# Attention scores in two fp32r parts, with even and odd heads on the two halves of TensorE's rows

### What does this kernel compute?

```python
x = x + 0.5 * moe(layernorm(x));  x = x + ssm(layernorm(x))
x = x + 0.5 * moe(layernorm(x));  x = x + 0.5 * mlp(layernorm(x))
x = x + attn(layernorm(x));       x = x + 0.5 * mlp(layernorm(x))

def attn(x):                                   # S = 2048, 16 heads, d_k = 8
    q, k, v = rope(heads(x @ Wq.T)), rope(heads(x @ Wk.T)), heads(x @ Wv.T)
    scores = einsum('bhqd,bhkd->bhqk', q, k) / sqrt(8)
    scores = where(causal, scores, -inf)
    ctx = einsum('bhqk,bhkd->bhqd', softmax(scores), v)
    return merge(ctx) @ Wo.T
```

### What does the change do?

q and k are split into two fp32r parts instead of three bf16 parts: four pairs of parts, 32 rows, one row of zeros (against ones) and two rows of maxima, 35 rows in all. Even heads lie on partitions 0 to 34 and odd heads on 64 to 98, so that their products use different halves of TensorE's rows. The mask is two products of 64 rows each, on the half of the head that it belongs to. The plan models each half as a resource of its own, and asks for maxima in pairs of an even and an odd head. The values, the reductions and the exponentials are as before.

```diff
-PARTS = 3
-PAIRS = [(a, b) for a in range(PARTS) for b in range(PARTS)]
-KR = len(PAIRS) * DK
+PARTS = 2
+ROWS = P // 2
+KR = PARTS * PARTS * DK
+KQ = KR + 1
 MR = 2
+KS = KQ + MR
...
+def row_half(key):
+    return key[2] % 2 if key[0] == "max" else key[3] % 2 if key[0] == "score" else None
...
                 for i in sorted(can[engine]):
+                    half = row_half(key) if engine == PE else None
+                    if half is not None and self.half_free[half] > now:
+                        continue
...
+                    if engine == PE and half is None and max(self.half_free) > now:
+                        break
...
     if stage == "max":
-        return [(PE, 4 + 0.42 * n + (59 if k == s // NG else 0), [(SPQ, ("loadq", s)), (SPQ, ("loadk", k)), *behind]),
+        return [(PE, 6, [(SPQ, ("loadq", s)), (SPQ, ("loadk", k)), (SPQ, ("ones", k)), (GPS, ("zeros", 2 * (s % QS) // QS)), *behind], 4 + 0.43 * n + (120 if k == s // NG else 0)),
...
     if stage == "score":
-        return [(PE, 4 + 0.42 * n + (59 if k >= TPC * c else 0), [(GPS, ("rows", s)), *behind] + [(SPQ, ("ones", q)) for q in range(c + 1)]),
+        return [(PE, 6, [(GPS, ("rows", s)), *behind], 4 + 0.43 * n + (120 if k >= TPC * c else 0)),
...
-        for hh in range(G):
+        for hh in range(0, G, 2):
             for t in range(TPC):
                 for k in range(s // NG + 1):
-                    yield pending + [("max", (s, hh, t, k), (MAXES,))]
+                    for odd in range(2):
+                        yield pending + [("max", (s, hh + odd, t, k), (MAXES,))]
...
-        ks_early = sb("ks_early", [KR + MR, NC // 2, NH, CH], BF16)
-        qs_early = sb("qs_early", [KR + MR, QS // 2, G, CH], BF16)
+        ks_early = sb("ks_early", [P, NC // 2, NH // 2, CH], F32R)
+        qs_early = sb("qs_early", [P, QS // 2, G // 2, CH], F32R)
...
-        mneg = sb("mneg", [P, 2, TPC, MR, G], BF16)
-        mrow = sb("mrow", [MR * G, 2, CH], BF16)
+        mneg = sb("mneg", [P, 2, TPC, 2, MR, G // 2], F32R)
+        mrow = sb("mrow", [MR * G, CH], F32R)
...
+        def head_rows(hh, n):
+            return slice(ROWS * (hh % 2), ROWS * (hh % 2) + n)
...
             def largest(s, hh, t, k):
-                i = e.matmul(psum[:, b, 0:n], qs[s % QS][0:KR, hh, tcol(t)], ks[k][0:KR, h, 0:n], start=True, stop=k != c)
+                i = e.matmul(psum[:, b, 0:n], qs[s % QS][rows, hp, tcol(t)], ks[k][rows, G // 2 * g + hp, 0:n], start=True, stop=k != c)
                 if k == c:
-                    i = e.matmul(psum[:, b, n - P:n], identb[:], mask_qk[:], start=False, stop=True)
+                    for j in range(2):
+                        i = e.matmul(psum[:, b, n - P:n], ident_half[head_rows(hh, ROWS), j, :], mask_qk[head_rows(hh, ROWS), j, :], start=False, stop=j == 1)
...
             def score(s, k, hh):
-                i = e.matmul(psum[:, b, lo:CH], ks[k // TPC][:, h, tcol(k % TPC)], qs[s % QS][:, hh, lo:CH], start=True, stop=not diag)
+                i = e.matmul(psum[:, b, lo:CH], ks[k // TPC][rows, G // 2 * g + hp, tcol(k % TPC)], qs[s % QS][rows, hp, lo:CH], start=True, stop=not diag)
                 if diag:
-                    i = e.matmul(psum[:, b, lo:lo + P], identb[:], mask_kq[:], start=False, stop=True)
+                    for j in range(2):
+                        i = e.matmul(psum[:, b, lo:lo + P], mask_qk[head_rows(hh, ROWS), j, :], ident_half[head_rows(hh, ROWS), j, :], start=False, stop=j == 1)
```

More of the change, by code:

```diff
@@ L63 @@
 FGS = 4
-LOADS = PARTS
+LOADS = 2 * PARTS
 Q = 4
@@ L130, in fill @@
     def fill(self, until):
-        gap = until - self.idle_at[PE]
+        gap = until - max(self.idle_at[PE], *self.half_free)
         count = int((gap - 150) * (1.0 if gap < 2000 else 0.7) / FILL)
@@ L194, in settle @@
                     self.idle_at[engine] = now + ns
+                    if half is not None:
+                        self.half_free[half] = now + ns + lag
                     end = now + ns + lag + HOP
@@ L207, in settle @@
             if not moved:
-                times = [t for t in [*self.idle_at.values(), *self.free_at] if now < t < math.inf] + [t for t, _ in events[:1]]
+                times = [t for t in [*self.idle_at.values(), *self.free_at, *self.half_free] if now < t < math.inf] + [t for t, _ in events[:1]]
                 assert times, [(e, [jobs[i][1] for i in sorted(can[e])][:4]) for e in ENGINES] + [jobs[k][:2] for k, n in waiting.items() if n][:20]
@@ L381, in late_jobs @@
                 (SCA, 640, [(GPS, key)] + ([(SPQ, ("rsplit", c - 1, what))] if c else []))]
-    if stage == "rest":
-        return [(GPS, 1300, [(SCA, ("rsum", *a))])]
     if stage == "rsplit":
-        return [(SCA, 640, [(GPS, ("rest", *a))]), (GPS, 1300, [(SCA, key)]), (SPQ, 400, [(GPS, key)], 3000)]
+        return [(GPS, 1300, [(SCA, ("rsum", *a))]), (SPQ, 400, [(GPS, key)], 3000)]
+    if stage == "zeros":
+        return [(GPS, 4500, [("phase", a[0])])]
     if stage == "loadk":
@@ L405, in late_jobs @@
         s, = a
-        return [(PE, 450, [(DVE, ("tops", s))]), (DVE, 450, [(PE, key)] + ([(GPS, ("rows", s - 2))] if s >= 2 else []), 0, [key + (0,)]),
+        return [(PE, 600, [(DVE, ("tops", s))]), (DVE, 690, [(PE, key)] + ([(GPS, ("rows", s - 1))] if s else []), 0, [key + (0,)]),
                 (GPS, 1100, [(DVE, key)], 2500)]
@@ L509, in prepare_steps @@
         steps += [one("proj2", what, 0, banks=(pool,)), one("proj2", what, 1, banks=(pool,)) + (one("rope") if what == 1 and c + 2 < NC else []),
-                  one("rsum", what), one("rest", what), one("rsplit", what) + (one("loadk") if what else [])]
+                  one("rsum", what), one("rsplit", what) + (one("loadk") if what else [])]
     return steps + [one("val", banks=(pool,))]
@@ L521, in max_steps @@
         n = 0
-        for hh in range(G):
+        for hh in range(0, G, 2):
             for t in range(TPC):
                 for k in range(s // NG + 1):
-                    yield pending + [("max", (s, hh, t, k), (MAXES,))]
-                    pending = [("rows", (s - 1,), (SIDE,))] if n == 1 and s else []
-                    n += 1
+                    for odd in range(2):
+                        yield pending + [("max", (s, hh + odd, t, k), (MAXES,))]
+                        pending = [("rows", (s - 1,), (SIDE,))] if n == 1 and s else []
+                        n += 1
         pending = [("tops", (s,), ())]
@@ L541, in make_plan @@
     plan.barrier(0)
+    plan.add("zeros", 0)
     top = max_steps()
@@ L628, in make_plan @@
     plan.barrier(1)
+    plan.add("zeros", 1)
     mlp = {c: iter(mlp_steps(1, c, ANY, (7,) if c < 2 else ANY)) for c in range(NC)}
@@ L679, in build @@
     place = plan.bank
-    part_rows = nc.dram_tensor("part_rows", [NC, 2, PARTS, DK, NH, CH], BF16, kind="Internal").ap()
+    part_rows = nc.dram_tensor("part_rows", [NC, 2, PARTS, 2, DK, NH // 2, CH], F32, kind="Internal").ap()
+    one_rows = nc.dram_tensor("one_rows", [1, NH // 2 * CH], F32, kind="Internal").ap()
     weight_rows = nc.dram_tensor("weight_rows", [P, NFW], F32, kind="Internal").ap()
@@ L717, in build @@
         ident = sb("ident", [P, P])
-        identb = sb("identb", [P, P], BF16)
-        mask_qk = sb("mask_qk", [P, P], BF16)
-        mask_kq = sb("mask_kq", [P, P], BF16)
+        ident_half = sb("ident_half", [P, 2, P], BF16)
+        mask_qk = sb("mask_qk", [P, 2, P], BF16)
         cols = sb("cols", [P, NCOL])
@@ L802, in build @@
         top[0] = late
-        ks_late = sb("ks_late", [KR + MR, NC // 2, NH, CH], BF16)
-        qs_late = sb("qs_late", [KR + MR, QS // 2, G, CH], BF16)
+        ks_late = sb("ks_late", [P, NC // 2, NH // 2, CH], F32R)
+        qs_late = sb("qs_late", [P, QS // 2, G // 2, CH], F32R)
         prob = sb("prob", [P, PR, CH])
@@ L865, in _ @@
             e.dma_start(wo[:], dram["WoT"]).then_inc(sem["ld_att"], 16)
-            e.dma_start(identb[:], dram["identb"]).then_inc(sem["ld_att"], 16)
+            e.dma_start(ident_half[:], dram["ident_half"]).then_inc(sem["ld_att"], 16)
             e.dma_start(mask_qk[:], dram["mask_qk"]).then_inc(sem["ld_att"], 16)
-            e.dma_start(mask_kq[:], dram["mask_kq"]).then_inc(sem["ld_att"], 16)
+            e.dma_start(one_rows, dram["ones"]).then_inc(sem["ones_row"], 16)
             e.dma_start(weight_rows, dram["mlp_w"]).then_inc(sem["fw_rows"], 16)
@@ L892, in ones @@
                 e.wait_ge(sem["phase"], 4 if c < NC // 2 else 8)
-                e.dma_start(ks[c][KR:KR + MR, :, :].rearrange("p h t -> p (h t)"), dram["ones"].broadcast_to((MR, NH * CH))).then_inc(sem[f"k_ones{c}"], 16)
+                e.wait_ge(sem["ones_row"], 16)
+                for odd in range(2):
+                    rows = slice(ROWS * odd + KR, ROWS * odd + KS)
+                    e.dma_start(ks[c][rows, :, :].rearrange("r h t -> r (h t)").bitcast(F32), one_rows.broadcast_to((KS - KR, NH // 2 * CH))).then_inc(sem[f"k_ones{c}"], 16)
             def rsplit(c, what):
```

(71 more changed lines are left out.)

20 lines of the change are left out of this document (8 added, 12 removed).

### Where does the old version spend its time?

The page is one execution under the profiler, slowest core; times in us unless marked ns, Lnnn a source line. Parts: engine busy times, 40 slices in busy tenths (PEclk is TensorE's granted clock), DMA queues, the critical chain, the costliest instruction groups (busy, mean ns, idle before and its releaser), DMA issues.

```text
span 845.5 us, 14552 instructions
## 1 busy us (share of the span) xinstructions
PE 804.1 (95%) x4834; PEld 419.5 (50%) x4840; DVE 630.7 (75%) x1488; ACT 518.5 (61%) x1071; POOL 190.8 (23%) x265
## 2 busy tenths in 40 slices
PE   5998999899988999999999999999999999989997
PEld 3555755676756553444333433433333333267776
DVE  6786787748755898889988888999898983066563
ACT  4565154566744453666635676665767677958675
POOL 3698378414520131220000000000000000022120
PEclk9999999899999998999978999999999999999999
DMA  6701000100532112110040000000000000000000
GB/s 194 279 1 51 2 2 0 54 2 2 136 88 50 41 49 69 41 34 16 16 66 5 17 1 15 16 1 16 2 2 1 2 1 2 1 2 2 26 3 26
DMA packets 17519, 28.14 MB, mean 33 GB/s; under 512 B 3502, under 2 KB 14254, under 8 KB 16690
## 3 DMA queue, kind: packets, MB, share of 16 engines
q1 hardware_dynamic: 15538, 26.74, 11.0%
q10 hardware_dynamic: 872, 0.16, 0.1%
q0 software_dynamic: 1024, 0.13, 0.1%
HBM read 22.68 MB, written 7.09 MB: 35 GB/s over the span
## 4 chain that ended last, share of the span: by engine, by line
PE 85%; DVE 5%; POOL 3%; issue 3%; ACT 2%; DMA 2%; ACTq 0%; SPq 0%; DVEq 0%; POOLq 0%
PE psum L1747 17%; PE psum L1857 16%; PE psum L1840 15%; PE psum L1819 15%; PE psum L1595 5%; PE psum L1726 2%; PE psum L1803 2%; PE psum L1842 2%; PE psum L1821 2%; DMA qs_early<-mrow 1%; PE psum L1576 1%; PE psum L1594 1%; DVE fg L1482 1%; PE psum L1866 1%; PE psum L1584 1%
## 5 line engine op out<-in xcount | busy, mean ns | idle before, releaser
L1229 ACT ACTIVATE prob<-psum 128x512 f32<-128x512 f32 (+3 forms) x640 | 297.6, 561 | 158.1 <-PE psum L1840 89.8
L1517 DVE TENSOR_REDUCE mpart<-psum 128x1 f32<-128x512 f32 (+3 forms) x640 | 350.7, 603 | 50.3 <-PE psum L1819 23.9
L1857 PE MATMUL psum<-prob,vaug 128*9 128x512 f32 (+3 forms) x1280 | 152.5, 539 | 0.1
L1747 PE MATMUL psum<-hidH,fw 128*128 128x512 f32 x288 | 119.8, 416 | 8.3 <-issue 5.4
L1747 PE MATMUL psum<-hidL,fw 128*128 128x512 f32 x288 | 116.4, 404 | 0.0
L1492 DVE TENSOR_TENSOR hidL<-fg,hidH 128x512 fp32r<-128x512 f32 x64 | 45.1, 706 | 53.8 <-ACT hidH L1190 53.7
L1819 PE MATMUL psum<-ks_early,qs_early 72*128 72x512 bf16 (+1 forms) x224 | 79.5, 374 | 5.4 <-issue 3.0
L1840 PE MATMUL psum<-qs_early,ks_early 74*128 74x512 bf16 (+3 forms) x224 | 80.8, 376 | 3.1 <-DMA qs_early<-mrow 1.7
L1819 PE MATMUL psum<-ks_early,qs_late 72*128 72x512 bf16 (+1 forms) x224 | 78.4, 358 | 0.5 <-DVE mpart L1517 0.3
L1840 PE MATMUL psum<-qs_late,ks_early 74*128 74x512 bf16 (+3 forms) x224 | 71.2, 358 | 0.3
L1188 ACT ACTIVATE fg<-psum,cols 128x512 f32<-128x512 f32 x64 | 44.0, 688 | 42.7 <-PE psum L1747 41.1
(11 more groups left out here) (187 smaller groups left out, 1221.9 us busy)
## 6 DMA issues: line engine op xcount, KB each, us to landing
weight_rows<-in_mlp_w SPq DMA_DIRECT2D x1, 2816.0 KB, 12.4
fw<-weight_rows SPq DMA_DIRECT2D x2, 1408.0 KB, 8.3
qs_early<-part_rows SPq DMA_DIRECT2D x24, 96.0 KB
ks_early<-part_rows SPq DMA_DIRECT2D x6, 384.0 KB
qs_late<-part_rows SPq DMA_DIRECT2D x24, 96.0 KB
ks_late<-part_rows SPq DMA_DIRECT2D x6, 384.0 KB
rope<-in_rope SPq DMA_DIRECT2D x8, 256.0 KB, 3.3
part_rows<-qparts SPq DMA_DIRECT2D x12, 128.0 KB, 2.3
```

Source lines behind the costliest of these rows:

```text
L1229: e.activation(prob[:, slot, lo:CH], psum[:, b, lo:CH], ACT.Exp, scale=SCALE).then_inc(read[b], 1)
L1517: e.tensor_reduce(mpart[:, s % 2, hh, t, k:k + 1], psum[:, b, 0:n], AX.X, ALU.max).then_inc(read[b], 1)
L1747: m = e.matmul(psum[:, b, :], wt, act, start=i == 0, stop=i == n - 1)
L1857: i = e.matmul(psum[32 * hh:32 * hh + DK + 1, b, lo:CH], vaug[:, k, G * g + hh, :], prob[:, slot, lo:CH], start=k == 0, stop=last, skip_gr ...
```

### What were the times without the change?

| | |
|---|---|
| profiled execution | 847.36 us, span 845.5 us |
| TensorE (PE) busy | 804.1 us, 95% |
| VectorE (DVE) busy | 630.7 us, 75% |
| ScalarE (ACT) busy | 518.5 us, 61% |
| first and last value product | 275.1 us, 743.1 us |
| maximum reductions | 640, 350.7 us busy |
| exponentials | 640, 297.6 us busy |
| mean granted TensorE clock | 0.979 |

### What was expected?

TensorE was taken to set attention's pace, and VectorE's maxima to bound it after the change. 845 - 36 (VectorE's idle time) - 4 (last stretch, through ScalarE) = 805 us, with a range of 775 to 852 us.

### Faster or slower?

Slower: a run takes 20.0% more time than it did.

The changed kernel takes 1,012.1 us (median of four runs, 1,003.42 to 1,037.32), the kernel before 843.8 us: a ratio of 1.2005, with a 95% interval of 1.1843 to 1.2167. The profiled execution has a span of 1,009.4 us and a mean granted TensorE clock of 0.83, where the one before had 845.5 us and 0.979.

A forecast was written before the change was run, and what follows sets the result against it.

The forecast's parts named there:

- Two heads' products run side by side, a pair in 0.22 us: Attention: an even and an odd head's products overlap on the two row halves; a tile costs 1.86 us, not 2.74.
- The fear that two weight loads, 0.38 us, would outlast a pair: Attention: two fp32r weight loads per pair, 0.38 us if they don't overlap, may outlast the pair's 0.22 us.
- TensorE falls below VectorE, and 36 us of VectorE's idle time are won: Attention with maxima (275 to about 700 us): only VectorE's idle share, about 12% or 50 us, can be won; 36 kept.
- Row loads are off the path: Loads of q and k rows, like parts, zeros and ones, are off the path and add no time.
- The last step gains 4 us: Last stretch of attention, without maxima: gives some 4 us through ScalarE.
- The mask's second product costs about nothing: Diagonal's mask in attention: two products where it was one, two heads side by side, at about no cost.
- The way to the other side: Attention: halves do not run side by side, 512 more mask products add 28 us, near 880 us; slower by over 2%: 0.16.

### Why was the prediction wrong?

The prediction was 805 us in a range of 775 to 852 us; the change measured 1,012.1 us, slower by 20%. Two steps failed above all: the clock was taken as given, and a pair of products was priced like one product.

- **Main cause: the clock.** The prediction priced every product and value block at the full clock of the kernel before and never asked whether the clock would hold. It does not: over long stretches of attention the granted clock is 0.50, the lower of its two levels (1.2 of 2.4 GHz), with TensorE busy for 30.00 of 30 us. A value block then takes 1.83 us where it took 0.98. The cause is the number of rows that a product uses, 33 or 35 where it was 72 or 74. In the kernel before, with its products cut to 33 and 35 rows and nothing else touched (bf16, one product at a time, the old order), the time rose from 844.9 to 1,272.5 us at a mean clock of 0.666. In the changed kernel, with every product over all 64 rows of its half (the added rows are zeros against ones), the mean clock went from 0.83 to 0.972 and the time from 1,012.1 to 910.7 us: 101 of the 168 us lost. Seven of attention's 16 steps ran at 0.50 to 0.92 in the changed kernel and took 106 us longer there, while steps at full clock in both kernels took the same (22.6 us in both for one, 45.4 us for another); the first step, 7 us shorter there, takes part of that back. What decides in which steps the clock falls is open: with 33 and 35 rows some steps stayed at 1.00, and with 64 rows in the order of before the clock still fell to 0.83 and 0.86 in two stretches of 50 us. The Trainium skill, in "TensorE: Matmul & The Clock Gate", Part 1, has the two levels, and they agree with the 0.50 and 1.00 here; it lets the clock go by how busy TensorE has lately been. Here TensorE at 100 of 100 us busy stayed at 0.50, so being busy was not enough.

- **"Two heads' products run side by side, a pair in 0.22 us": they can, but a pair costs more, and often there is none.** At full clock a maximum product and a score product of heads on different halves start at 564.91 and 564.93 us. With 64 rows, in 100 us at full clock, 152 of 281 products started as a pair and the others alone. Between pairs in the middle of a tile 0.23 us was usual, nearly the price. But right behind a value block the next product started 0.34 us after a pair, and a value block started 0.43 us after a last pair, where it had started 0.31 us after a last product: some 0.2 us per tile that the prediction put at nothing. The fear that two weight loads, 0.38 us, would outlast a pair did not come true in that form: a load takes 0.18 us (0.10 in bf16 before), and the longest of these distances is 0.34 us where no bank is waited for. Whether the loads have a part in the 0.34 us is not shown.

- **"TensorE falls below VectorE, and 36 us of VectorE's idle time are won": wrong even at full clock.** A tile (four heads, 512 queries, 128 keys) has four maximum and four score products, as a rule, and a value block. The products, priced at 0.88 us, stretch over 1.94 us in one tile with 64 rows (nine products, one of them short; eight took 1.90 us before), and that tile takes 2.96 us, against 2.88 us before. In the 100 us at full clock the kernel with 64 rows got through 281 products and the kernel before through 284. VectorE's idle time before the full-width maxima did not fall but rose, from 31.4 to 46.8 us. Between the products TensorE waits for banks that VectorE and ScalarE, with three each, give back one at a time (0.30 and 0.23 us in this tile), and the products behind such a wait start alone. Neither reader's own work sets the pace: with 64 rows and the k rows loaded in groups of eight the kernel took 904.9 us, with half the columns left out of each maximum 892.7 us, and with half left out of each exponential 893.8 us, where 35 to 50 us less had been expected of one or the other. "TensorEngine Tiling (Array Packing)" in the Trainium skill, under PSUM Bottleneck, says that copying out of PSUM may become the limit once tiling makes TensorE four times as fast; in these runs, with two halves, halving either reader brought only 11 to 12 us. Two accounts remain, and no run separates them: TensorE's own pairs and value blocks, which kept it busy for 97 and 99.5 of 100 us in these two runs, or two chains through its fixed order (value block, product, maximum, free bank; value block, product, exponential, value block) that are about equally long.

- **"Row loads are off the path": wrong.** TensorE stands for 22.00 us before its first maximum product, where it stood 3.02 us before the change. The load of the first chunk's k rows keeps a DMA share of 0.11 there, about two of 16 engines. With 64 rows, and the transfers then cut into groups of eight rows, the stop fell from 22.53 to 16.54 us and the time from 910.7 to 904.9 us. "DMA: Bandwidth & Descriptors" in the Trainium skill, under Rules for kernel authors, says that the outermost dimension of a transfer bounds how many engines carry it; the shares of 0.11 with two outer groups and 0.53 with eight rows are near two and eight of 16 and agree. The rate rose only from 49 to 74 GB/s.

- **"The last step gains 4 us": wrong.** At full clock it takes 35.4 us where it took 29.2. The new order is the reason: planned as before, with the other changes kept, the step took 29.3 us. For the whole kernel that order gave 917.9 us, not less than 904.9, but also a lower mean clock (0.955 against 0.974), so what it is worth in the other steps is open.

- **"The mask's second product costs about nothing"** was not isolated by a run.

- **The way to the other side** named halves that do not run side by side, ending near 880 us. The time went to that side by another way.

Of the 60 us that are left with 64 rows and the split load (904.9 against 844.6 us), in the profiled executions 17.7 us lie before the first value product (292.8 against 275.1 us) and 39.7 us between the first and the last. Of attention's 16 steps, counted from 0, the losers are 4 and 12, the first of a chunk of queries (40.5 and 55.2 us against 26.9 and 44.4), 0 and 1 (17.1 and 21.3 us against 9.0 and 13.6) and the last (6 us). Part of that is only moved, as step 3 takes 9.2 us instead of 18.7. In step 0 the clock is 0.60 and the DMA share 0.68; what holds these steps was not tried.

### What carries over to other kernels?

When a change makes products smaller in rows, price the clock first: here fewer rows at the same columns left TensorE as busy as ever, and a product took 0.42 us where it had taken 0.22. Padding the unused rows with zeros against ones added no columns and gave back 101 us, though the longer rows of ones must be loaded, and the first step got slower (9.2 to 16.3 us). And before time saved on one engine is booked as won, follow one tile from block to block: the products' saving came back as waits for banks and as dearer pairs, a few tenths of a microsecond each.

### What did the runs show that was not expected?

- Rows that carry only zeros in one operand were enough: 29 to 31 such rows per product lifted the mean clock from 0.83 to 0.972, with nothing else changed in the products.
- The clock can stay down while TensorE is never idle: 100.00 of 100 us busy at 0.50 in the kernel before with 33 and 35 rows. With 33 and 35 rows it does not always fall, though: in the changed kernel it was 0.99 from 564 to 594 us, and 1.00 in the last two steps (870 to 900 us, for one).
- By their DMA shares of 0.53 and 0.11, about eight of 16 DMA engines carried 74 GB/s in the k load, and about two carried 49 GB/s.
